# Cross-attention on eight cores: the first six groups dealt anew, and a batch's high parts moved to GpSimd

## The edit

The steps of groups 0 to 5 are dealt anew: value chunks mostly stand in pairs, and each group from 0 on gets one query unit ahead of the scores of the next. The copies of queries 2 to 6 stand ahead of a group's exponentials instead of between them or behind them. The high parts of the second batch element's input (5 copies of 128x512) go from ScalarE to GpSimd, between the normalisations of groups 1 and 2; their low parts stay on VectorE, in groups 2 and 3, one place earlier. The high part of the first context chunk goes from ScalarE to VectorE. The output weights are split one a group, and the banks are dealt to fit.

```diff
-RING = (4, 5, 6, 7)
-EARLY_BANK = {("Q", 0): 0, ("Q", 1): 4, ("Q", 2): 4, ("Q", 3): 7, ("V", 0): 4, ("Q", 4): 7, ("V", 1): 4, ("Q", 5): 7,
-              ("V", 2): 5, ("Q", 6): 6, ("Q", 7): 7, ("V", 3): 4, ("Q", 8): 5}
+RING = (7, 5, 6, 4)
+EARLY_BANK = {("Q", 0): 0, ("Q", 1): 4, ("Q", 2): 4, ("Q", 3): 4, ("V", 0): 4, ("Q", 4): 7, ("V", 1): 7, ("Q", 5): 4,
+              ("V", 2): 4, ("Q", 6): 7, ("Q", 7): 5, ("V", 3): 6, ("Q", 8): 4}
...
 STEPS = chunks_of("A", 0, A_AHEAD) + [("Q", 0), ("Q", 1)]
-STEPS += [("S", 0)] + chunks_of("A", A_AHEAD, KC)
-STEPS += [("S", 1), ("Q", 2), ("B", 0), ("B", 1), ("B", 2)]
-STEPS += [("S", 2), ("Q", 3), ("B", 3), ("V", 0), ("B", 4), ("B", 5)]
-STEPS += [("S", 3), ("Q", 4), ("B", 6), ("V", 1), ("B", 7)]
-STEPS += [("S", 4), ("Q", 5), ("V", 2), ("Q", 6)]
+STEPS += [("S", 0), ("A", 4), ("A", 5), ("A", 6), ("Q", 2)]
+STEPS += [("S", 1), ("A", 7), ("Q", 3), ("B", 0), ("B", 1)]
+STEPS += [("S", 2), ("B", 2), ("B", 3), ("V", 0), ("Q", 4)]
+STEPS += [("S", 3), ("V", 1), ("B", 4), ("B", 5), ("Q", 5)]
+STEPS += [("S", 4), ("B", 6), ("B", 7), ("V", 2), ("Q", 6)]
 STEPS += [("S", 5), ("Q", 7), ("V", 3), ("Q", 8)]
...
-V_PARTS = {0: {0: (8,), 1: (9,), 2: (10,), 3: (11,)}, 1: {3: (12, 13)}, 2: {0: (14,), 3: (15,)}}
-TURN_V = {(1, 0): (0,), (1, 1): (1, 2), (4, 0): (3,), (4, 1): (4,)}
-QUERIES_AT = {1: (2,), 2: (3,), 3: (4,), 4: (5, 6), 5: (7, 8)}
-QUERIES_AT.update({p: (p + Q_AHEAD,) for p in range(O_BEHIND, GROUPS - Q_AHEAD)})
-WO_SPLIT = {5: (WO, WO + 1), 6: (WO + 2,), 7: (WO + 3,), 8: (WO + 4,)}
+V_PARTS = {0: {1: (8,), 2: (9,), 3: (10,)}, 1: {3: (11, 12)}, 2: {1: (13,), 3: (14,)}, 3: {3: (15,)}}
+TURN_V = {(1, 0): (0, 1), (1, 1): (2,), (4, 0): (3,), (4, 1): (4,)}
+QUERIES_FIRST = {p: p + 1 for p in range(1, O_BEHIND)}
+QUERIES_WITHIN = {p: p + Q_AHEAD for p in range(O_BEHIND, GROUPS - Q_AHEAD)}
+QUERIES_LAST = {O_BEHIND - 1: (7, 8)}
+WO_SPLIT = {O_BEHIND - 1 + k: (WO + k,) for k in range(CC)}
...
-X_SPLIT.update({1: [(1, 0), (1, 1), (1, 2)], 2: [(1, 3), (1, 4)]})
+SECOND_X_LOW = {2: (0, 1, 2), 3: (3, 4)}
+SECOND_X = {(1, 0): 0, (1, 1): 1, (1, 2): 2, (2, 0): 3, (2, 1): 4}
...
                     for h in range(HG):
                         normalise(p, h)
+                        if (p, h) in SECOND_X:
+                            c = SECOND_X[p, h]
+                            pool.wait_ge(first_x_loaded[c], 2 * DMA)
+                            nc.gpsimd.tensor_copy(x_s[:, 1, 0, c, :], x_raw[:, c, :]).then_inc(x_high, 1)
                         for v in V_PARTS.get(p, {}).get(h, ()):
                             v_low_part(v)
...
-                for k in range(KC):
+                weight_high(0)
+                for k in range(1, KC):
                     context_high(k)
                     weight_high(k)
...
                 for p in range(GROUPS):
                     if p >= O_BEHIND:
                         o_high_part(p - 2)
+                    if p in QUERIES_FIRST:
+                        copy_queries(QUERIES_FIRST[p])
                     for h in range(HG):
                         exps(p, h)
...
+                dve.wait_ge(ctx_loaded[0], DMA)
+                nc.vector.tensor_copy(context(0, 0), raw_context(0)).then_inc(first_ctx_high, 1)
+                dve.wait_ge(first_ctx_high, 1)
...
                     reciprocals(p, 0)
+                    for c in SECOND_X_LOW.get(p, ()):
+                        x_low_part(1, c)
...
                     reciprocals(p, 1)
```

More of the change, by code:

```diff
@@ L67 @@
 V_BANK = (5, 6, 7)
-RING = (4, 5, 6, 7)
-EARLY_BANK = {("Q", 0): 0, ("Q", 1): 4, ("Q", 2): 4, ("Q", 3): 7, ("V", 0): 4, ("Q", 4): 7, ("V", 1): 4, ("Q", 5): 7,
-              ("V", 2): 5, ("Q", 6): 6, ("Q", 7): 7, ("V", 3): 4, ("Q", 8): 5}
-EARLY_TURN = 2
+RING = (7, 5, 6, 4)
+EARLY_BANK = {("Q", 0): 0, ("Q", 1): 4, ("Q", 2): 4, ("Q", 3): 4, ("V", 0): 4, ("Q", 4): 7, ("V", 1): 7, ("Q", 5): 4,
+              ("V", 2): 4, ("Q", 6): 7, ("Q", 7): 5, ("V", 3): 6, ("Q", 8): 4}
+EARLY_TURN = 0
 A_AHEAD = 4
@@ L175, in cross_attention @@
         ctx_high, ctx_low, w_high, w_low = sem("ctx_high"), sem("ctx_low"), sem("w_high"), sem("w_low")
+        first_ctx_high = sem("first_ctx_high")
         chunk_used, k_done, k_copied = sem("chunk_used"), sem("k_done"), sem("k_copied")
@@ L327, in _ @@
                     move_probs(sp, n)
-                sp.wait_ge(v_done, CC)
+                place_values(slice(ROUND_A, CC), values_b)
                 load_wo(0)
                 load_wo(1)
-                place_values(slice(ROUND_A, CC), values_b)
                 for n in range(ROUND_A + 1, ROUND_A + CC - 1):
@@ L430, in x_high_part @@
                     else:
-                        act.wait_ge(first_x_loaded[c], DMA * (b + 1))
+                        act.wait_ge(first_x_loaded[c], DMA)
                     if b > 1:
@@ L491, in _ @@
                             v_high_part(v)
-                        for n in QUERIES_AT.get(p, ())[:1]:
-                            if h == HG - 2:
-                                copy_queries(n)
+                        if p in QUERIES_WITHIN and h == HG - 2:
+                            copy_queries(QUERIES_WITHIN[p])
                     if 2 <= p < O_BEHIND:
@@ L500, in _ @@
                         weight_high(n)
-                    for n in QUERIES_AT.get(p, ())[1:]:
+                    for n in QUERIES_LAST.get(p, ()):
                         copy_queries(n)
@@ L511, in context_low @@
                 def context_low(k):
-                    dve.wait_ge(ctx_high, k + 1)
+                    if k > 0:
+                        dve.wait_ge(ctx_high, k)
                     nc.vector.tensor_tensor(context(1, k), raw_context(k), context(0, k).bitcast(F32),
@@ L620, in product @@
                                                 ctx_s[:, a, k, :], start=k == 0 and i == 0, stop=k == KC - 1 and i == 2)
+                    if k == 0:
+                        pe.wait_ge(first_ctx_high, 1)
                     if k < KEYS_BY_PASS:
@@ L668, in clear_bank @@
                         pe.wait_ge(exp_done, HG * (GROUPS - 1) + TAIL_BANK[step] + 1)
-                    elif step == ("Q", 3):
+                    elif step == ("Q", 4):
                         pe.wait_ge(values_turned, ROUND_A)
-                    elif step in (("V", 2), ("Q", 6)):
+                    elif step in (("Q", 7), ("V", 3)):
                         pe.wait_ge(values_turned, ROUND_A + V_BANK.index(ring_bank[step]) + 1)
```

## The computation

```python
q = _heads(hidden_states @ to_q_w)            # 32 x 512 x 640, weights 640 x 640
h_txt = _sdpa(q, _heads(ehs_txt @ to_k_w), _heads(ehs_txt @ to_v_w))   # 32 x 77 x 1024 context
...
out = _merge(h_txt) + ...
out = out @ to_out_w + to_out_b
out = (out + residual) / RESCALE
```

## Where the time went without the edit

| | |
|---|---|
| time, median of 3 runs (range) | 238.97 us (238.48 to 239.79) |
| the profiled execution's own time, and its span on the slowest core | 238.22 us, 236.4 us |
| busy: TensorE, weight load, VectorE, ScalarE, GpSimd | 226.0, 172.6, 154.1, 157.9, 95.0 us |
| granted clock of TensorE, 40 to 50, 50 to 60, 60 to 70 us | 0.95, 0.88, 1.00 |
| start of the scores of groups 0, 1, 2, 3 | 39.38, 47.16, 56.06, 64.55 us |
| start of the scores of groups 4, 5, 6 | 72.98, 82.89, 93.24 us |
| all waits of TensorE for another engine, to 110 us | 6.4 us in 6 waits |

### One profiled run, no edit

The page is one execution under the profiler, slowest core; times in us unless marked ns, Lnnn a source line. Parts: engine busy times, 40 slices in busy tenths (PEclk is TensorE's granted clock), DMA queues, the critical chain, the costliest instruction groups (busy, mean ns, idle before and its releaser), DMA issues.

```text
span 236.4 us, 4949 instructions; the slowest of 8 cores (232.8 to 236.4 us)
## 1 busy us (share of the span) xinstructions
PE 226.0 (96%) x1646; PEld 172.6 (73%) x1646; DVE 154.1 (65%) x332; ACT 157.9 (67%) x748; POOL 95.0 (40%) x143
## 2 busy tenths in 40 slices
PE   7699999799998999999999999999999999999984
PEld 2699988788777566866866866867767768667753
DVE  0474571577779879866868976856756757767315
ACT  2465684969967978967878866857758658648110
POOL 2003305744564343428546537336235245265100
PEclk9799999979999999999999999999999999999999
DMA  5999996035444785646765546346436346455315
GB/s 131 266 313 298 316 291 211 5 82 125 96 112 114 227 209 155 167 125 174 241 205 175 147 120 175 93 137 167 107 112 163 95 128 162 120 155 144 97 67 222
DMA packets 21905, 38.10 MB, mean 161 GB/s; under 512 B 2600, under 2 KB 9496, under 8 KB 21880
## 3 DMA queue, kind: packets, MB, share of 16 engines
q1 hardware_dynamic: 17746, 25.98, 40.3%
q0 software_dynamic: 3232, 10.49, 14.4%
q10 hardware_dynamic: 902, 1.32, 1.8%
HBM read 18.96 MB, written 5.24 MB: 102 GB/s over the span
## 4 chain that ended last, share of the span: by engine, by line
PE 67%; DMA 11%; DVE 7%; ACT 6%; SPq 3%; issue 1%; POOL 1%; ACTq 1%
PE bank L683 26%; PE bank L727 25%; PE bank L699 8%; PE bank L714 7%; DMA x_raw<-x 5%; ACT probs L448 5%; DMA weights_raw<-wk 5%; DVE x_split L525 2%; DVE turned L544 2%; SPq L296 2%; DMA probs_t<-turned 1%; DVE x_raw L566 1%; POOL probs L364 1%; PE bank L652 1%; SPq L225 1%
## 5 line engine op out<-in xcount | busy, mean ns | idle before, releaser
L448 ACT ACTIVATE probs<-bank,neg_max 128x77 f32<-128x77 f32 x320 | 100.8, 365 | 20.9 <-DVE neg_max L530 20.8
L364 POOL TENSOR_TENSOR probs<-probs,rsum 128x308 f32<-128x308 f32 x80 | 58.9, 736 | 93.3 <-DVE rsum L536 92.6
L448 ACT ACTIVATION_READ_ACCUMULATOR probs<-bank,neg_max 128x1 f32 x320 | 78.4, 245 | 0.0
L683 PE MATMUL bank<-x_split,wq_split 128*128 128x512 f32 x300 | 75.5, 404 | 0.7 <-DVE v_turned L549 0.5
L544 DVE STREAM_TRANSPOSE turned<-probs 128x384 f32<-128x384 f32 x80 | 55.2, 692 | 25.2 <-POOL probs L364 25.0
L727 PE MATMUL bank<-o_t,wo_split 128*128 128x512 f32 x300 | 71.4, 392 | 0.0
L683 PEld LDWEIGHTS bank<-x_split,wq_split 128*128 128x128 f32 x300 | 56.0, 192 | 15.3 <-DVE v_turned L549 1.4
L727 PEld LDWEIGHTS bank<-o_t,wo_split 128*128 128x128 f32 x300 | 55.9, 188 | 13.6 <-issue 1.7
L530 DVE TENSOR_REDUCE neg_max<-bank 128x4 f32<-128x308 f32 x80 | 32.5, 469 | 13.8 <-PE bank L699 13.8
L464 ACT ACTIVATE o_t<-bank 128x512 fp32r<-128x512 f32 x20 | 12.4, 618 | 31.7 <-PE bank L714 31.7
L699 PEld LDWEIGHTS bank<-keys,queries 32*128 32x128 f32 x640 | 19.7, 186 | 15.3 <-issue 14.5
(11 more groups left out here) (31 smaller groups left out, 116.1 us busy)
## 6 DMA issues: line engine op xcount, KB each, us to landing
probs_t<-turned SPq DMA_DIRECT2D x78, 156.0 KB
tile_out<-x POOLq DMA_DIRECT2D x15, 256.0 KB, 3.4
out<-tile_out POOLq DMA_DIRECT2D x15, 256.0 KB, 2.4
weights_raw<-wk SPq DMA_DIRECT2D x8, 320.0 KB, 9.3
x_raw<-x SPq DMA_DIRECT2D x10, 256.0 KB, 11.2
x_raw<-x POOLq DMA_DIRECT2D x10, 256.0 KB, 3.3
weights_raw<-wq SPq DMA_DIRECT2D x5, 320.0 KB, 11.5
wo_raw<-wo SPq DMA_DIRECT2D x5, 320.0 KB, 3.8
```

The source lines that it names most:

```text
L364: nc.gpsimd.tensor_tensor(tiles_of(h), tiles_of(h), rsum[:, n % 2, h, :].unsqueeze(2).to_broadcast([P, QT, N_TXT]), ALU.mult).then_inc(pro ...
L448: last = nc.scalar.activation(tiles_of(h)[:, t, :], bank(h)[:, t * N_TXT:(t + 1) * N_TXT], ACT.Exp, bias=neg_max[:, n % 2, h, t:t + 1], ac ...
L683: last = nc.tensor.matmul(bank_of("Q", n), wq_s[:, w, c, g * P:(g + 1) * P], x_s[:, b % 2, a, c, :], start=c == 0 and i == 0, stop=c == CC ...
```

## Forecast, written ahead of the run

It took TensorE as nearly full but not the only limit, with VectorE's load in groups 2 and 3 remaining. Gains 1.25 + 1.63 + 0.50, less 1.1 and about 0.6, made 1.7 us: 237.3 us, range 235.4 to 239.5.

## Measured

Change in run time: +1.9%.

The kernel became slower: 244.12 us in the median (243.61 to 247.1, 4 runs) against 239.38 us (238.48 to 243.43, 4 runs), a ratio of 1.0193 with a 95% interval of 1.015 to 1.0237. Timed again later, beside the last experiments, the changed kernel stood at 1.0154 (1.0102 to 1.0206). Runs in which one die was disturbed are left out of all ratios.

The account below looks back on a forecast made before the run.

Parts of the forecast that it names:

- a gap of 1.25 us: TensorE's longest idle gap, ahead of the scores of group 1; expected to go, 1.25 us gained.
- one of 0.50 us: TensorE's idle gap before the second query unit of group 4; expected to go as that unit moves, 0.50 us gained.
- the gap of 0.76 us: TensorE's wait ahead of the scores of group 4; expected to grow to about 1.9 us.
- 4.15: Most the change can win between the scores of groups 0 and 6: three idle gaps and one slow query unit.
- the slow query unit: Query unit after the 1.25 us gap, 5.34 us where its sisters take 3.71; expected to go, 1.63 us gained.
- The feared cost: GpSimd's five copies, 0.6 to 1.3 us each, delaying the next maxima; TensorE's longer wait at group 4's scores gives back 1.1.
- The step that failed: The saving on TensorE up to the scores of group 4 was carried into the whole time, 1.7 us net.
- all waits beyond it: Smaller waits, no place named, counted as about 0.6 us more lost.
- The prediction's way to a slower kernel: GpSimd copies over 1.3 us push maxima of groups 2 and 3 each 2 us later: 240.5 us; slower had chance 0.12.

Follow-up runs that it names:

- the last comparison: Timed on one chip against the kernel before: changed kernel as is, 1.0154; changed kernel with only load order put back, 1.0019; kernel before with only loads moved, 1.0041.

## Review

### Why the prediction was wrong

It forecast 237.3 us (235.4 to 239.5); 244.12 us was measured, against 239.38 us before.

**The gains were there, up to a point.** It counted a gap of 1.25 us ahead of the scores of group 1 and one of 0.50 us ahead of the second query unit of group 4 as gone. Both went. (With the gap of 0.76 us and the slow query unit they add to 4.14 us, which it gave as 4.15.) In the mean of the cores the stretch from the scores of group 0 to those of group 5 fell from 42.8 to 41.1 us.

**One gain was taken from a single core.** It counted 1.63 us for the query unit behind the scores of group 1, which took 5.34 us at a lowered clock (0.63 from 48 to 52 us). That was so on the slowest core alone, the one that the profile's page showed; on the other seven this unit took 3.69 to 3.74 us after the same gap, as on core 4:

```profile
48.81 3.74 PE L683 MATMUL bank<-x_split,wq_split 128*128 128x512 f32 x15
```

**The feared cost was too large.** GpSimd's copies were estimated at 0.6 to 1.3 us each and the wait at the scores of group 4 at 1.9 us, up from 0.76. The copies took 0.61 us (one of them 1.07), the wait was 0.91 us. The 0.76 was again the slowest core's alone: the other seven had waited 1.21 to 1.25 us there, so on them this wait shrank.

**The step that failed: that what TensorE gains by group 4 lasts.** The sum ended at the scores of group 4; for all waits beyond it held 0.6 us. It left out another step of a group, the value sum, which waits for probabilities that VectorE transposes and DMA moves, and it left out SyncE's order, in which 640 KB of output weights had come to stand right ahead of the moves of group 4. VectorE's path had not become shorter (from the maxima of group 2 to those of group 3 it took 9.6 us before, 9.8 after): the first move of group 4 was issued 44.5 us after the scores of group 0 before, 44.1 after, in the mean. The last one landed 3.2 us after the end of the issue before, 5.5 us after it in the changed kernel. TensorE, which came to that value sum 1.9 us earlier after those scores, met moves that landed 1.9 us later: it waited 1.7 to 3.8 us on each core for the value sum of group 4, where before it had not waited on any. The prediction had said itself that VectorE's load was not removed, and still let the saving through to the end.

**The main cause of the measured outcome** is this wait and the clock that fell behind it. On the slowest core the wait was 2.98 us; behind it the clock stood at 0.50, the lower of its two levels of 1.2 and 2.4 GHz, from 96 to 100 us, and the scores and query unit that took 1.13 and 3.69 us before took 2.00 and 5.80. That makes 2.98 + 0.87 + 2.11 = 5.96 us lost. Against it stands the 1.8 us that the same core had gained up to the scores of group 5, so that from the scores of group 0 to those of group 7 it took 66.6 us where it had taken 62.1; in the mean of the cores, 65.6 for 62.4. With the order of the loads put back alone, the wait at that step and the fall behind it were gone on all cores (the stretch from the scores of group 6 to those of group 7 went from 10.4 to 9.1 us in the mean, as before the change), and the kernel stood at 1.0019 (0.998 to 1.0058) to the one before, where the change as it is stood at 1.0154 (1.0102 to 1.0206) timed beside it. The order of the loads alone, put into the kernel before, cost 1.0041 (1.0003 to 1.0079): late loads and an early TensorE together make the loss. The Trainium skill, "DMA: Bandwidth & Descriptors", section "Queues, rings and completion order", says that on each DMA engine the descriptors of an issuing engine's queue are consumed in ring order, so what SyncE issues later is taken up later. The traces agree: with the loads right ahead, the moves on the slowest core landed 5.5 us after the end of their issue; with the loads ahead of the values they landed 2.5 to 3.7 us after it on the eight cores, where the changed kernel timed beside it had 3.3 to 5.4.

Not all of the 4.7 us between the medians is shown to be the change's. In the profile of the changed kernel two stretches at a clock of 0.81 come on top: one from 12 to 38 us, with which the scores of group 0 start 1.3 us later in the mean than in the profile of the kernel before, and one from 114 to 136 us, which cost each of cores 0 to 3 2.1 us. The first is no part of the change, as another comparison showed it with the loads alone moved in the kernel before; the second stands in no later profile of the changed kernel, and its cause stays open.

**The warning that was on record was another one.** The prediction's way to a slower kernel was GpSimd's copies at over 1.3 us and output weights split just in time. Neither occurred. Filling the gap at the value sum of group 4 with a query unit did not help either (1.0139, 1.0042 to 1.0236): a wait of 2.4 us then stood at the first output projection, on all eight cores, because the whole chain from the probabilities of group 4 is late for TensorE. Undoing the earlier start of the keys alone left the kernel at 1.0131 (1.0032 to 1.0231), with the wait at the value sum of group 4 on seven cores.

**Where the gain went once the order is right** is only partly settled. With the loads ahead of the values, the value sum of group 3 waited up to 3.2 us, since the values were placed behind the loads and it started just as they had landed; the waits at the value sums of groups 3 and 4 together still were 1.16 us in the mean, against 1.85. The moves of group 4 themselves would hardly have held TensorE: their last one landed 50.7 us after the scores of group 0 in the mean, and in the changed kernel TensorE was there after 50.3. Loads issued behind the moves of group 4, so that they stand ahead of neither, were not tried.

### What to carry to other kernels

An engine that gets its work earlier gains only as far as the next thing that another path delivers: ahead of a new order, list for each later step what it waits for (here scores, value sums and output projections), and when that is ready after the change. A swap of two lines in a queue of transfers is part of such an order; bulk that nobody needs yet does not belong right ahead of a small transfer that the bottleneck engine waits for. A gain read on the slowest core should be looked up on the others first.

### What the runs showed of the hardware

An idle time of TensorE costs more than its length, and not always. In one execution of the changed kernel a wait of 0.78 us had no consequence, one of 2.88 us cost 3.1 us more in the work behind it. But with the two loads of output weights put back ahead of the values, a wait of 3.18 us at the value sum of group 3, ahead of a query unit, left that unit at 3.74 us on one core, while 2.02 us on another made it 4.68. With a query unit moved into the gap, all eight cores waited 2.4 us ahead of the first output projection: six took 5.3 to 6.4 us for it, two 3.7. The length of the wait alone does not say whether the clock falls.

The clock also stood at 0.81 from about 12 to 38 us on all eight cores, in the first profile of the changed kernel and in all three profiles of the last comparison, which was made on one chip, one of them of the kernel before with only the loads moved. It was absent from the profiles of the kernel before, of the changed kernel with its old start and of the one with the gap filled. So it goes with neither the old nor the new program. In the mean of the cores, the scores of group 0 started at 39.2 to 39.4 us with it, at 37.0 to 38.1 without. The Trainium skill, "TensorE: Matmul & The Clock Gate", section "Seeing it yourself", tells of a peak-current limiter that takes a whole die to 13/16 (0.81) of the clock once three of its cores run dense matmuls, and holds it while that load lasts. The level agrees, and all eight cores run dense matmuls here in every profile. These traces do not show it held: the clock was back at 1.00 after some 26 us with every core still at work, on one die of one profile it fell to 0.81 again from 114 to 136 us, and three profiles do not show it at all. Here the measurement decides.
